# A cross-attention and feed-forward kernel on eight cores: the opening's PSUM banks and all engine orders rewritten

## The chip, the cores and the metric

The kernel runs on the eight cores of one Trainium2 chip. Each core is given 512 of the 4096 rows and works alone: no core waits for another. The metric is the device time in microseconds of the slowest core, as the median over runs. Inside a core five instruction streams run side by side and meet only at semaphores: TensorE (PE: matrix products and transposes), VectorE (DVE), ScalarE (ACT), GpSimd (POOL), and SyncE (SP), which here issues every DMA. Matrix results land in PSUM, which has eight banks; all other on-chip data lies in SBUF.

## The reference, cut to what matters

```python
x = x + _L0_xattn_ref(_layernorm(x), ctx_512, L0_xattn_Wq, L0_xattn_Wkv, L0_xattn_Wo)
    # 16 heads of 32; q = x Wq.T, k and v from 154 context rows; softmax; times Wo.T
x = x + _L0_ffn_ref(_layernorm(x), L0_ffn_W_fc, L0_ffn_W_proj)
    # y = relu(x W_fc.T)^2 W_proj.T with 2048 hidden columns, then five spike steps, summed, over 5
x = x + _L1_xattn_ref(_layernorm(x), ctx_512, ctx_512, ...)
    # one head of 512: q, k, v with biases, softmax over 154 scores, times v
x = x + _L1_ffn_ref(_layernorm(x), L1_ffn_CB, L1_ffn_SCB, L1_ffn_bias)
    # x CB.T, times SCB/127 by column, plus bias
```

x is (2, 2048, 512) and the context (2, 154, 256), all in fp32.

## The kernel before, in words

A core's 512 rows are four row tiles of 128 (t = 0 to 3). Products that need accuracy are made of three: both operands are split in a high part (fp32r) and the rest (fp32r), and `split_matmul` (L66 to L68) adds hi*hi, hi*lo and lo*hi. The high part of a weight is cast by ScalarE (`weight_hi`, L548), the rest is formed by GpSimd (`weight_lo`, L383), each weight tile being 128x512. Weights come through a ring of seven raw buffers: SyncE loads the j-th weight only once GpSimd has finished weight j-7, and GpSimd takes them in one fixed numbering.

The stages are:

- **Opening.** VectorE normalises each row tile (`normalised`, L858), with GpSimd forming the inverse deviation. TensorE transposes it (`rows_a`, L1257) into a PSUM bank from the table `psum_opening`; ScalarE takes the high part out (`rows_hi`), VectorE the rest (`rows_lo`, L873). TensorE also makes the keys of the first attention in two halves (`keys0_bank`, L1293), which ScalarE (`keys0_first`, L563) and VectorE (`keys0_second`, L891) move to SBUF, and the queries of the first four heads, in two halves of 256 rows (`first_queries`). Where TensorE has nothing to do it multiplies ones by ones (`warm`, L1252).
- **First attention.** Sixteen steps s (four groups of four heads, times four row tiles). A step is two score matmuls (`scores`, L1330) into two of the four banks of psum_rows: steps 0, 2, 4... into banks 0 and 1, steps 1, 3, 5... into 2 and 3 (`score_banks`). VectorE takes the maxima (L896), ScalarE the exponentials (`exponents`, L579), VectorE the inverse sums (L901), GpSimd normalises (L414). `scores(s)` waits for the exponentials of step s-2. Then come transposes, products with the values, and the output product.
- **Feed-forward.** `hidden(f)` makes one of 16 hidden blocks (12 matmuls of 512 columns), ScalarE and VectorE square and split it (`relu`, `square`, `hidden_hi`, `hidden_lo`), and `project(f, t)` adds it to the rows of tile t.
- **End.** Per row tile: five spike steps on VectorE (L987, L998), a turn (`turn`), scores, softmax (L660), the turn of the probabilities (`probs1_turned`, L1479 and L1481), the values, a residual, another turn, the last linear product and the store.

The order of the work on each engine is written out by hand as one list of calls per engine. An engine works strictly down its list, so an instruction that waits holds all that stand behind it.

In the kernel before `psum_opening` was tr0, tr1, tr0, tr1 (the two banks of psum_tr), and tiles 2 and 3 each waited until the tile two before had left its bank. The second half of the keys lay in bank 1 of psum_rows, which `scores(0)` overwrites, so `scores(0)` waited for ScalarE's and for VectorE's move of the keys.

## Time and profile before

| what | value |
|---|---|
| median of 2 runs | 201.94 us (201.77 to 202.1) |
| the profiled execution's own time | 201.63 us |
| its span on the slowest core (core 6) | 200.1 us |
| spans of the other seven cores | 197.1 to 198.6 us |
| PE busy, of the span of core 6 | 191.2 us (96%) |
| DVE, ACT, POOL busy | 115.6, 106.1, 99.1 us |
| PE on the chain that ended last | 88% |

An execution's time lies 1.53 us above the span of its slowest core (201.63 against 200.1). The page of the profile is that of core 6; each core can also be asked by itself, and core 0 (span 198.4 us) is used below for all that is alike on the cores 0 to 5 and 7. A row of instructions gives start, duration, engine, line, operation and, in brackets, how long the engine had been idle and who released it.

### The profile page before, as it was taken

The page shows a single profiled execution, that of the slowest core. Times are in us where ns is not written, and L with a number is a line of the kernel's source. Part 1 is how long each engine was busy: PE and PEld are TensorE (multiplying, and loading weights), DVE is VectorE, ACT ScalarE, POOL GpSimd, SP SyncE. Part 2 cuts the span into 40 slices and gives each one's busy share as a digit, 9 for nine tenths or more (in the row PEclk, how much of TensorE's full clock was granted, in tenths as well). Part 3 has the DMA queues.
Part 4 walks back from the last instruction along what each step waited for, and adds up shares of the span by engine and source line. Part 5 has one row for each costly group of instructions (what it writes and reads, how often), then busy time and mean ns, then how long its engine had stood idle before and what let it go on. Part 6 is the DMA issues. An engine that isn't in the chain of part 4 may idle for free.

```text
span 200.1 us, 4016 instructions; the slowest of 8 cores (197.1 to 200.1 us)
## 1 busy us (share of the span) xinstructions
PE 191.2 (96%) x1070; PEld 152.0 (76%) x1070; DVE 115.6 (58%) x214; ACT 106.1 (53%) x296; POOL 99.1 (50%) x130
## 2 busy tenths in 40 slices
PE   7589999999999999999999999999999999979994
PEld 7487777757666589988888888888888889957783
DVE  2665265686785467263923337444975697894462
ACT  2233888878595134276457172726460146756750
POOL 2562395484789080058729146843571046151480
PEclk9969999999999999999999999999999999999999
DMA  5899708000050007812451728350700000000014
GB/s 131 191 334 271 203 10 300 20 0 3 2 170 0 5 0 165 244 10 95 99 170 52 182 81 209 96 169 0 188 24 5 2 0 3 0 0 0 2 56 157
DMA packets 11653, 18.25 MB, mean 91 GB/s; under 512 B 1424, under 2 KB 4496, under 8 KB 11504
## 3 DMA queue, kind: packets, MB, share of 16 engines
q1 hardware_dynamic: 11632, 17.99, 31.7%
q8 instruction: 10, 0.16, 0.3%
q14 instruction: 11, 0.09, 0.2%
HBM read 16.68 MB, written 1.05 MB: 89 GB/s over the span
## 4 chain that ended last, share of the span: by engine, by line
PE 88%; DMA 4%; DVE 3%; issue 3%; SPq 1%; ACT 0%; DVEq 0%; ACTq 0%
PE psum_rows L66 11%; PE psum_rows L67 10%; PE psum_rows L68 10%; PE psum_rows L1330 5%; PE psum_tr L1342 5%; PE psum_o L66 5%; PE psum_o L67 4%; PE psum_o L68 4%; PE psum_q L66 4%; PE psum_q L68 4%; PE psum_q L67 4%; DMA wk_sb<-wk 4%; PE psum_tr L1257 3%; PE psum_q L1408 2%; PE psum_o L1359 2%
## 5 line engine op out<-in xcount | busy, mean ns | idle before, releaser
L383 POOL TENSOR_TENSOR fc_lo<-raw,fc_hi 128x512 fp32r<-128x512 f32 x20 | 26.6, 1337 | 31.4 <-ACT fc_hi L548 31.4
L383 POOL TENSOR_TENSOR pr_lo<-raw,pr_hi 128x512 fp32r<-128x512 f32 x16 | 23.3, 1459 | 13.2 <-ACT pr_hi L548 13.2
L579 ACT ACTIVATE exps<-psum_rows,minus_max 128x154 f32<-128x154 f32 x64 | 24.0, 398 | 7.3 <-DVE minus_max L896 6.3
L972 DVE TENSOR_TENSOR h_lo<-pt,h_hi 128x512 fp32r<-128x512 f32 x16 | 19.0, 1197 | 10.3 <-ACT h_hi L621 10.2
L414 POOL TENSOR_TENSOR probs<-exps,inv_sum 128x512 f32<-128x512 f32 x16 | 16.7, 1043 | 15.0 <-DVE inv_sum L901 14.6
L66 PE MATMUL psum_rows<-pr_hi,h_hi 128*128 128x512 f32 (+1 forms) x64 | 23.9, 374 | 0.0
L67 PE MATMUL psum_rows<-pr_lo,h_hi 128*128 128x512 f32 (+1 forms) x64 | 23.3, 364 | 0.0
L68 PE MATMUL psum_rows<-pr_hi,h_lo 128*128 128x512 f32 (+1 forms) x64 | 23.3, 363 | 0.0
L967 DVE SCALAR_TENSOR_TENSOR pt<-psum_o,pt 128x512 f32<-128x512 f32 x8 | 5.5, 688 | 15.8 <-ACT pt L615 15.8
L907 DVE COPY pt<-psum_tr 128x512 f32<-128x512 f32 x16 | 10.9, 687 | 6.3 <-PE psum_tr L1342 4.0
L987 DVE SCALAR_TENSOR_TENSOR x_rows<-psum_rows,spike_thr,x_rows 128x512 f32<-128x512 f32 x15 | 11.2, 749 | 5.4 <-PE psum_rows L68 4.6
L896 DVE TENSOR_REDUCE minus_max<-psum_rows 128x4 f32<-128x616 f32 x16 | 12.3, 794 | 3.0 <-PE psum_rows L1330 2.9
L548 ACT CAST fc_hi<-raw 128x512 fp32r<-128x512 f32 x20 | 12.3, 618 | 3.2 <-DMA raw<-weights 3.2
L579 ACT ACTIVATION_READ_ACCUMULATOR exps<-psum_rows,minus_max 128x1 f32 x64 | 13.7, 215 | 0.0
L66 PEld LDWEIGHTS psum_rows<-pr_hi,h_hi 128*128 128x128 f32 x64 | 12.1, 189 | 2.1 <-issue 0.4
L68 PEld LDWEIGHTS psum_rows<-pr_hi,h_lo 128*128 128x128 f32 x64 | 12.1, 188 | 2.0
L66 PE MATMUL psum_o<-xt_hi,fc_hi 128*128 128x512 f32 (+1 forms) x36 | 13.5, 374 | 0.1
L66 PE MATMUL psum_q<-xt_hi,fc_hi 128*128 128x512 f32 (+1 forms) x36 | 13.5, 374 | 0.0
L68 PE MATMUL psum_q<-xt_hi,fc_lo 128*128 128x512 f32 (+1 forms) x36 | 13.4, 371 | 0.0
L68 PE MATMUL psum_o<-xt_hi,fc_lo 128*128 128x512 f32 (+1 forms) x36 | 13.3, 371 | 0.0
L67 PE MATMUL psum_o<-xt_lo,fc_hi 128*128 128x512 f32 (+1 forms) x36 | 13.3, 371 | 0.0
L67 PE MATMUL psum_q<-xt_lo,fc_hi 128*128 128x512 f32 (+1 forms) x36 | 13.3, 370 | 0.0
(203 smaller groups left out, 479.2 us busy)
## 6 DMA issues: line engine op xcount, KB each, us to landing
raw<-weights SPq DMA_DIRECT2D x44, 256.0 KB, 4.0
x_rows<-x SPq DMA_DIRECT2D x4, 256.0 KB, 4.3
wq_sb<-wq SPq DMA_DIRECT2D x1, 1024.0 KB, 7.1
out<-x_rows SPq DMA_DIRECT2D x3, 256.0 KB, 2.1
wk_sb<-wk SPq DMA_DIRECT2D x2, 256.0 KB, 7.4
wv_sb<-wv SPq DMA_DIRECT2D x2, 256.0 KB, 8.1
wk_sb<-wk SPq DMA_DIRECT2D x1, 512.0 KB, 8.9
wv_sb<-wv SPq DMA_DIRECT2D x1, 512.0 KB, 10.7
```

Source lines behind the costliest of these rows:

```text
L66: nc.tensor.matmul(out, stat[0], mov[0], start=start, stop=False)
L67: nc.tensor.matmul(out, stat[0], mov[1], start=False, stop=False)
L68: return nc.tensor.matmul(out, stat[1], mov[0], start=False, stop=stop)
L383: nc.gpsimd.tensor_tensor(lo, raw[:, j % RAW_RING], hi.bitcast(F32), ALU.subtract).then_inc(w_lo_done, 1)
L414: nc.gpsimd.tensor_tensor(first, tile[:, :, 0:P], scale.to_broadcast([P, GH, P]), ALU.mult)
L548: nc.scalar.copy(weight(j)[0], raw[:, j % RAW_RING]).then_inc(w_hi_done, 1)
L579: ins = nc.scalar.activation(exps[:, s % 2, h * CTX:(h + 1) * CTX], score_banks(s)[:, h // 2, (h % 2) * CTX:(h % 2 + 1) * CTX], ACT.Exp, b ...
L896: nc.vector.tensor_reduce(minus_max[:, s % RING], score_banks(s).rearrange("p a (h c) -> p a h c", h=2), AX_X, ALU.max, negate=True).then_ ...
L907: nc.vector.tensor_copy(pt[:, b], probs_bank(g, b)).then_inc(pt_done_dve, 1)
L972: nc.vector.tensor_tensor(h_lo[:, f % HELD], hidden_rows[:, f % 3], h_hi[:, f % HELD].bitcast(F32), ALU.subtract).then_inc(h_lo_done, 1)
L987: nc.vector.scalar_tensor_tensor(out=x_rows[:, t], in0=psum_rows[:, t], scalar=spike_thr[:, t, n:n + 1], in1=x_rows[:, t], op0=ALU.is_gt, ...
L1330: mm = nc.tensor.matmul(score_banks(s)[:, two], q[heads, g, t * P:(t + 1) * P], keys0[heads, g].rearrange("p j n -> p (j n)"), start=True, ...
```

## The change

- `psum_opening` becomes tr0, tr1, psum_o, tr0. The third row tile has a bank of its own and waits for none to be emptied; the fourth goes to tr0 and waits for the first tile alone.
- The second half of the keys goes to bank 2 of psum_rows, which `scores(1)` overwrites. So `scores(0)` waits for ScalarE's move of the keys only, and `scores(1)` for VectorE's.
- `centred` (ScalarE, end stage) also waits for the square of the tile two before.
- The lists of all five engines are new. Each holds the same calls as before, but TensorE's has one more `warm`.

```diff
-    psum_opening = (psum_tr[:, 0], psum_tr[:, 1], psum_tr[:, 0], psum_tr[:, 1])
+    psum_opening = (psum_tr[:, 0], psum_tr[:, 1], psum_o[:], psum_tr[:, 0])
...
             if t >= 2:
                 act.wait_ge(tr_filled[n], t - 1)
+                act.wait_ge(squared_done[n], t - 1)
...
-                nc.vector.tensor_scalar(keys0[:, 2:4, j], psum_rows[:, 1, 0:2 * CTX].rearrange("p (g n) -> p g n", g=2),
+                nc.vector.tensor_scalar(keys0[:, 2:4, j], psum_rows[:, 2, 0:2 * CTX].rearrange("p (g n) -> p g n", g=2),
...
-            if t >= 2:
-                pe.wait_ge(tr_lo_done["a"], t - 1)
+            if t == T - 1:
+
+                pe.wait_ge(tr_lo_done["a"], 1)
             transpose_rows("a", t, xn, psum_opening[t])
...
             if s == 0:
                 pe.wait_ge(k_done_act, 2)
+            if s == 1:
+
                 pe.wait_ge(k_done_dve, 2)
...
         rows_a(0)
+        warm()
+        warm()
+        warm()
         rows_a(1)
+        warm()
         keys0_bank(0)
         rows_a(2)
-        warm()
-        warm()
         first_queries(0)
         keys0_bank(1)
-        warm()
         rows_a(3)
-        values0(0)
         scores(0)
         scores(1)
+        values0(0)
+        first_queries(1)
         queries(1, 0)
-        first_queries(1)
         queries(1, 1)
-        values0(1)
         queries(1, 2)
         scores(2)
```

On TensorE the program opens as follows before (xn is the normalised tile, wk0_sb the key weights, and L1252 the ones):

```order
L1252 MATMUL psum_rows<-ones 128x128 x15
L1257 MATMUL psum_tr<-ident,xn 128x128 x8
L1293 MATMUL psum_rows<-ctx_sb,wk0_sb 128x154 x4
L1257 MATMUL psum_tr<-ident,xn 128x128 x4
L1252 MATMUL psum_rows<-ones 128x128 x2
L66 MATMUL psum_q<-xt_hi,wq_hi 128x256
```

and as follows after the change, where lines from L1252 on have moved by one to four:

```order
L1253 MATMUL psum_rows<-ones 128x128 x15
L1258 MATMUL psum_tr<-ident,xn 128x128 x4
L1253 MATMUL psum_rows<-ones 128x128 x3
L1258 MATMUL psum_tr<-ident,xn 128x128 x4
L1253 MATMUL psum_rows<-ones 128x128
L1295 MATMUL psum_rows<-ctx_sb,wk0_sb 128x154 x4
L1258 MATMUL psum_o<-ident,xn 128x128 x4
L66 MATMUL psum_q<-xt_hi,wq_hi 128x256
```

Two of the ones products that stood between the third row tile and the first queries are gone (the third, between the second keys and the fourth row tile, too), and four stand ahead of the keys. On SyncE the first half of the key weights is now loaded ahead of the first query weight and the context, and the second half of the key weights behind the second query weight.

The next place is TensorE in the end stage, from the turn of tile 2 for its scores (xn) on; xd is tile 1 for the last product, probs1 the probabilities of tile 2. Before:

```order
L1257 MATMUL psum_tr<-ident,xn 128x128 x4
L66 MATMUL psum_rows<-v1_hi,pt1_hi 128x512
L67 MATMUL psum_rows<-v1_lo,pt1_hi 128x512
L68 MATMUL psum_rows<-v1_hi,pt1_lo 128x512
L1489 MATMUL psum_rows<-v1_rest,pt1_hi 128x512
L1474 MATMUL psum_q<-m,xc_t 128x154 x4
L1257 MATMUL psum_tr<-ident,xd 128x128 x4
L1479 MATMUL psum_q<-ident,probs1 128x128
```

After:

```order
L1493 MATMUL psum_rows<-v1_rest,pt1_hi 128x512
L1478 MATMUL psum_q<-m,xc_t 128x154 x4
L66 MATMUL psum_rows<-fc_hi,xt_hi 128x512
L67 MATMUL psum_rows<-fc_lo,xt_hi 128x512
L68 MATMUL psum_rows<-fc_hi,xt_lo 128x512
L1258 MATMUL psum_tr<-ident,xd 128x128 x4
L1483 MATMUL psum_q<-ident,probs1 128x128
```

One step of the last linear product of tile 0 (three matmuls) now stands between the scores of tile 2 and the turn of tile 1.

The third place is ScalarE in the feed-forward stage, after the change, around the cast of the weight of hidden block 11: the two L615 are the relus of the blocks 9 and 10, L621 splits block 7, and the first fc_hi is that weight.

```order
L548 CAST pr_hi<-raw 128x512
L615 ACTIVATE pt<-psum_q 128x512
L621 CAST h_hi<-pt 128x512
L548 CAST fc_hi<-raw 128x512
L548 CAST pr_hi<-raw 128x512
L615 ACTIVATE pt<-psum_o 128x512
L548 CAST fc_hi<-raw 128x512
```

Before, the same cast stood ahead of the relu of block 9 (the L615 here):

```order
L548 CAST pr_hi<-raw 128x512
L600 CAST v1_rest<-v1_rows 128x512
L621 CAST h_hi<-pt 128x512
L548 CAST fc_hi<-raw 128x512
L621 CAST h_hi<-pt 128x512
L548 CAST pr_hi<-raw 128x512
L615 ACTIVATE pt<-psum_q 128x512
```

So the cast now waits for TensorE to finish block 9. On TensorE the hidden blocks 6 to 13 come earlier among the projections than before. Between block 9 and block 11 there stand now block 10, one half projection and one whole one.

## Rows read from the trace of the kernel before

**Rows 1.** Spans and mean granted clock of cores 2 and 6

```profile
core 2: 198.6 us, clock 1.000
...
core 6: 200.1 us, clock 0.989
```

**Rows 2.** Stages of core 0: us, busy by engine, granted clock, DMA share, GB/s

```profile
16.90:60.00 43.10, 43.10 (x280) 28.69 (x280) 28.16 (x57) 33.92 (x147) 28.09 (x38) 1.00 0.37 102
...
176.00:180.00 4.00, 2.78 (x16) 1.94 (x14) 3.52 (x15) 2.96 (x7) 0.59 (x1) 1.00 0.00 0
```

**Rows 3.** The same view, opening of core 6, then one stretch of core 2

```profile
12.00:14.00 2.00, 2.00 (x12) 1.97 (x10) 0.87 (x3) 0.93 (x2) 0.95 (x4) 0.50 1.05 317
...
12.00:14.00 2.00, 2.00 (x19) 2.00 (x18) 0.96 (x3) 0.93 (x2) 0.84 (x4) 1.00 0.98 298
```

**Rows 4.** Waits of PE, core 6, then core 2: us in total, times, longest us

```profile
PE psum_tr L1257 <- DVE xn L858: 2.2, 2, 2.0
...
PE psum_rows L1293 <- DMA wk_sb<-wk: 0.8, 1, 0.8
...
PE psum_tr L1257 <- DVE xn L858: 1.9, 1, 1.9
```

**Rows 5.** Timeline of PE, core 0: start, us, instruction, idle before

```profile
10.81 1.29 PE L1293 MATMUL psum_rows<-ctx_sb,wk_sb 128*128 128x154 f32 x8 [1.44 <-DMA wk_sb<-wk]
11.94 0.60 PE L1257 MATMUL psum_tr<-ident,xn 128*128 128x128 f32 x4
12.38 0.61 PE L1252 MATMUL psum_rows<-ones 128*128 128x128 f32 x4
12.74 0.36 PE L66 MATMUL psum_q<-xt_hi,wq_hi 128*128 128x256 f32 x1
...
14.23 1.21 PE L1293 MATMUL psum_rows<-ctx_sb,wk_sb 128*128 128x154 f32 x8
15.28 0.38 PE L1252 MATMUL psum_rows<-ones 128*128 128x128 f32 x2
15.50 0.60 PE L1257 MATMUL psum_tr<-ident,xn 128*128 128x128 f32 x4
15.94 1.02 PE L1271 MATMUL psum_q<-wv_sb,ctx_sb 128*128 128x512 f32 x2
16.89 1.31 PE L1330 MATMUL psum_rows<-keys,q 64*128 64x308 f32 x8
...
21.05 1.02 PE L1271 MATMUL psum_q<-wv_sb,ctx_sb 128*128 128x512 f32 x2
...
22.14 0.39 PE L67 MATMUL psum_tr<-xt_lo,wq_hi 128*128 128x512 f32 x1
22.37 0.39 PE L68 MATMUL psum_tr<-xt_hi,wq_lo 128*128 128x512 f32 x1
22.69 1.31 PE L1330 MATMUL psum_rows<-keys,q 64*128 64x308 f32 x8
```

**Rows 6.** Timeline of DVE and POOL in the opening of core 0

```profile
12.21 0.69 DVE L848 BATCH_NORM_STATS2 stats<-x_rows 128x6 f32<-128x512 f32 x1 [0.71 <-DMA x_rows<-x]
...
14.46 0.55 DVE L858 TENSOR_SCALAR xn<-x_rows,mean_var,rstd 128x512 f32<-128x512 f32 x1 [1.28 <-POOL rstd L396]
15.62 0.98 DVE L891 TENSOR_SCALAR keys<-psum_rows,pair_mask 128x308 f32<-128x308 f32 x2 [0.62 <-PE psum_rows L1293]
16.53 1.28 DVE L873 TENSOR_TENSOR xt_lo<-psum_tr,xt_hi 128x512 fp32r<-128x512 f32 x2
```

**Rows 7.** Timeline of the end stage, core 0

```profile
175.14 1.29 PE L1474 MATMUL psum_q<-m,xc_t 128*128 128x154 f32 x8
...
177.04 0.63 PE L1257 MATMUL psum_tr<-ident,xd 128*128 128x128 f32 x4 [0.61 <-ACT xd L632]
...
178.27 0.30 PE L1479 MATMUL psum_q<-ident,probs 128*128 128x128 f32 x1 [0.60 <-ACT probs L660]
```

**Rows 8.** Groups by line (page of core 6): out<-in, count, busy us, mean ns

```profile
L383 POOL TENSOR_TENSOR fc_lo<-raw,fc_hi 128x512 fp32r<-128x512 f32 x20 | 26.6, 1337 | 31.4 <-ACT fc_hi L548 31.4
```

More of the change, by code:

```diff
@@ L692, in _ @@
         exponents(1)
-        weight_hi("wq", 2)
-        values0()
-        weight_hi("wq", 3)
+        weight_hi("wo", 0)
         exponents(2)
@@ L832, in _ @@
         softmax(3)
+        probs1_hi(3)
+        rows_d(2)
         unscaled(1)
[L834 removed]
+        unscaled(2)
         squared("d", 1)
[L836 to L837 removed]
+        centred("d", 3, xd)
         squared("d", 2)
[L839 removed]
+        rows_d(3)
         squared("d", 3)
[L841 removed]
         unscaled(3)
@@ L1067, in _ @@
         stats_a(2)
+        normalised(1)
         moments_a(2)
-        normalised(1)
         rows_lo("a", 0, psum_opening[0])
@@ L1108, in _ @@
         move_probs(1, 0)
+        maxima(11)
         inverse_sums(10)
-        rest1_parts()
-        maxima(11)
+        move_probs(1, 2)
         maxima(12)
-        attended_lo(0)
-        move_probs(1, 2)
         inverse_sums(11)
         move_probs(1, 3)
+        attended_lo(0)
+        values1()
+        maxima(13)
         inverse_sums(12)
-        maxima(13)
         move_probs(1, 4)
@@ L1292, in keys0_bank @@
                 for k in range(KC):
-                    mm = nc.tensor.matmul(psum_rows[:, bank, (g % 2) * CTX:(g % 2 + 1) * CTX],
+                    mm = nc.tensor.matmul(psum_rows[:, 2 * bank, (g % 2) * CTX:(g % 2 + 1) * CTX],
                                           wk0[:, k, g * P:(g + 1) * P], ctx_sb[:, k], start=(k == 0), stop=(k == KC - 1))
@@ L1539, in _ @@
         scores(3)
+        queries(1, 3)
         values0_rest()
-        queries(1, 3)
-        keys1(0)
+        values0(1)
         queries(2, 0)
@@ L1727, in _ @@
         scores1(2)
+        linear(0, 0)
         turn("d", 1)
         probs1_turned(2)
-        linear(0, 0)
         linear(0, 1)
+        linear(0, 2)
         turn("c", 3)
@@ L1735, in _ @@
         linear(1, 0)
+        linear(0, 3)
         linear(1, 1)
-        linear(1, 2)
         probs1_turned(3)
         turn("d", 2)
-        linear(0, 2)
+        linear(1, 2)
         values_out(3)
-        linear(0, 3)
         linear(2, 0)
-        linear(1, 3)
-        turn("d", 3)
         linear(2, 1)
         linear(2, 2)
+        turn("d", 3)
+        linear(1, 3)
         linear(2, 3)
@@ L1750, in _ @@
         linear(3, 1, 0)
+        linear(3, 2, 0)
         linear(3, 0, 1)
-        linear(3, 2, 0)
         linear(3, 1, 1)
```

508 lines of the change are left out of this document (253 added, 255 removed).

## The prediction

> **What bounds the kernel now.** I read the spans first, then the stages of one core, then its timeline where TensorE is not busy. The spans fall in two kinds: core 6 takes 200.1 us and core 2 198.6 [rows 1], like the other six (197.1 to 198.5, core 0 198.4). The metric is the slowest core, so the change must be read twice: what it does on every core, and what it does to the 1.5 us by which core 6 stands alone. The rows on stages show that TensorE is busy for all of 16.9 to 60 us on core 0, and that ScalarE is busy for 33.92 of those 43.1; idle time of TensorE is 1.2 us in 176 to 180 [rows 2]. The rest of it lies ahead of 10.8 us, where the last word is a DMA's: the keys' matmuls wait 1.44 us for their weights [rows 5]. From 10.81 us on TensorE is a full train. A change of order can then win only by taking work out of the train, by closing its gaps at the end, or by keeping the clock up.
>
> Core 6 is the odd one for its clock: in 12 to 14 us it was granted 0.50 of full speed (the lower of the two levels, 1.2 GHz) and issued 12 matmuls, where core 2 issued 19 at 1.00 (2.4 GHz) [rows 3]. Before it fell, TensorE of core 6 had stood idle for 2.0 us ahead of the second transpose and 0.8 us ahead of the keys [rows 4].
>
> **What the named part of the change is worth: nothing by itself.** The third row tile waited for its bank, but on core 0 it started at 11.94, when the eight matmuls of the keys ahead of it had been issued, and shows no idle time [rows 5]. Scores(0) waited for VectorE's move of the keys, which ended at 15.62 + 0.98 = 16.60, while TensorE came to it at 16.89 [rows 5, 6]. Neither wait ended last. They only permit another order, and the gain is that of the order.
>
> **Opening, step by step, on core 0.** The keys still start at about 10.8: the same bytes are loaded ahead of them, in another order (bounds: 10.5 to 11.3; I keep 10.8). The third tile follows at 11.94. Then four instructions of ones are gone: the queries start at 12.38 in place of 12.74, that is 0.36 earlier. They take 14.23 - 12.74 = 1.49, so the second keys start at 13.87 and end at 14.92 (1.05 to the next start [rows 5]). The fourth tile is now held by its data, not by TensorE: its normalised rows are ready at 14.46 + 0.55 = 15.01 [rows 6], with a tenth for the signal 15.1. It takes 0.44, so scores(0) starts at 15.55 in place of 16.89 and takes half of the 1.24 that the two steps take. Scores(1) now bears the wait for VectorE: the keys can be moved from 15.1 to 16.1, TensorE comes at 16.2, so the wait costs 0 to 0.2. Scores(1) ends at 16.8, values0(0) at 17.3. The second half of the queries needs the low parts of the last two tiles, which VectorE makes in 1.28 behind the keys, to 17.4: start 17.5, 1.49 long, then three query steps of 3 x 0.23 each, 2.1 together: scores(2) starts at 21.1 in place of 22.69 [rows 5]. That is 1.6 earlier, but the second values0, done by then before, is still owed: it cost 22.14 - 21.05 less one matmul of 0.23 = 0.86. Net gain **0.7**. It is about what the six ones instructions took out of the train weigh (0.36 + 0.22); bounds 0 (the data of the fourth tile come later) and 1.0.
>
> **First attention.** The calls are the same, so TensorE's work is unchanged. ScalarE is at 79% there [rows 2] and paces the scores, since scores(s) wait for the exponentials of s-2. Ahead of the first exponentials it now also casts the third and fourth query weights, in a pause that it had (its next start depends on the maxima, which VectorE can start only at 17.4, against 17.8 before: 16.53 + 1.28 [rows 6]). So ScalarE's chain runs 0.4 earlier and is 1.2 shorter, against TensorE's 0.7. I charge 0.2 for scores that come a tenth or two too early (bounds 0 and 0.9: the whole lead is given back and a little more).
>
> **Feed-forward.** Same work; a stall can come where blocks follow each other faster than their weights. GpSimd needs two passes of 1.3 for each block (20 rows of fc at 1337 ns [rows 8]), 2.7 in all, and a block is 12 x 0.23 = 2.8 of TensorE. The nearest place is block 11: its weight is now cast behind the relu of block 9. From the end of block 9 TensorE has block 10, half a projection and a whole one before it, 2.8 + 0.35 + 0.7 = 3.9. ScalarE needs about 0.3 for the signal, three casts or relus of 0.5, and GpSimd 1.3: 3.1. Margin 0.8, cost 0.
>
> **End stage.** The turn of tile 1 stood idle for 0.61, the turn of the probabilities for 0.60 [rows 7]. The chains behind them are unchanged: the scores end at 175.14 + 1.29 = 176.43, the residual's output is there at 177.04, the softmax at 178.27. A step of the last linear product (0.7, and 0.1 for the change of operand type) now fills the first gap wholly. Then the second is 178.27 - 176.43 - 0.8 - 0.5 = 0.5 in place of 0.60. Saved: **0.7**. Bounds: 0 (VectorE, which is busy for 3.52 of the 4.0 us there [rows 2], is late with the residual) and 1.2 (both gaps closed).
>
> **The clock.** Three ones products (0.22 each, 15.28 to 15.50 [rows 5]) now stand in the gap of 2.0 on core 6, and one more ahead of the keys. The idle time there falls from 2.8 to about 1.9 in two pieces of 1.3 and 0.6. Core 2 kept its clock with one piece of 1.9 [rows 3, 4]. So I expect no drop, and the slowest core is then one like core 2: 200.1 - 198.6 = **1.5** saved. The Trainium skill, "TensorE: Matmul & The Clock Gate", Part 1, says that the chip's look at the engine's activity is not tied to the kernel's start, so that one kernel meets its clock changes at different places; by that rule a drop may come for all the filling, and the sum would be 1.5 higher. This trace has cores 2 and 6 with nearly the same gaps and only one of them slowed, which agrees.
>
> **Sum**, against the profiled execution's 201.63: - 1.5 - 0.7 + 0.2 - 0.7 = -2.7, so 198.9. The median of the runs shown is 201.94, 0.3 above that execution, and nothing says which of the two the next median will be like; I take half of it: **199.1**.
>
> **Rivals.**
> - *One core still loses its clock* (0.20). For it: core 6 and core 2 differ by little [rows 3, 4], and the keys still wait for a DMA. Then 199.1 + 1.5 = 200.6.
> - *The opening's lead is lost to ScalarE or to data* (0.12): exponentials late for the scores, or a fourth tile later than 15.0. Then 199.1 + 0.9 = 200.0.
> - *The change does nothing* (0.05): no wait it names ended last. Then clock, opening and end stay: 201.3 to 201.9.
> - *Both gaps of the end close, the opening gains 1.0 and ScalarE costs nothing* (0.08, of which 0.04 lie below 197.9): 199.1 - 0.5 - 0.3 - 0.2 = 198.1, and 197.8 with keys that start 0.3 earlier.
> - *Slower: block 11 and those behind it wait for weights* (0.05). The cast is behind relu(9), and its raw load stands on SyncE behind one that waits for GpSimd. If the weight is ready 0.8 later than I reckon, every further tenth is a tenth of TensorE, and the ring hands the delay on to blocks 12 to 15. It decides from 2.8 us of stall in all, say 0.9 at each of four blocks, 3.6: 202.7. Against it: GpSimd stood idle for 31.4 us ahead of such passes [rows 8].
>
> **How the numbers follow.** The forecast has 0.50, with its own range 198.4 to 199.9. The lower end of the range, 198.2, leaves out most of the best case, and the upper, 201.2, takes in the clock rival with 0.6 for other terms and leaves out the case of no effect and the slow one. About 2% is what a measurement of this kernel can tell from no change: faster is below 197.9, slower above 206.0. Faster 0.04, same 0.94, slower 0.02 (a stall at every block).
>
> **What would show it.** Clock: no core under 0.995. Opening: scores(0) at 15.5 on a core like core 0, the fourth tile with a short wait for xn, and scores(2) at 21.1. End: the 0.61 gone, 0.5 left ahead of the turned probabilities. No wait of TensorE between 22 and 157. It is wrong if the keys start after 11.3, or if a core's span stays at 200.

## The result: slower by 0.6%, where a gain of 1.4% was forecast

The changed kernel takes 203.05 us (median of 43 runs, 201.81 to 226.96), the kernel before 202.07 (42 runs). The ratio is 1.0056, with a 95% interval of 1.0042 to 1.0070. The forecast was 199.1 and its range ended at 201.2. The profiled execution of the changed kernel took 202.78 us. Executions in which a whole die was slower (as in the one of 226.96), or that lie over 1.5% above the fastest, are left out of the ratios and of all counts below.

The first view again is that of the spans. It answers to [rows 1].

```profile
core 0: 199.8 us, clock 1.000
core 1: 200.9 us, clock 0.990
...
core 3: 199.4 us, clock 0.999
...
core 6: 200.6 us, clock 0.991
core 7: 200.2 us, clock 0.989
```

Three cores have a lower mean clock, where one had it before, and the five others take 199.4 to 199.9 us in place of 197.1 to 198.6. So there are two losses, and they must be kept apart: one that every core bears, and one of the clock. I use core 0 for the first, as in the prediction, and follow it from the front. This is TensorE's timeline on core 0, which answers to [rows 5].

```profile
11.36 1.29 PE L1295 MATMUL psum_rows<-ctx_sb,wk_sb 128*128 128x154 f32 x8 [1.91 <-DMA ctx_sb<-ctx_t]
12.48 0.60 PE L1258 MATMUL psum_o<-ident,xn 128*128 128x128 f32 x4
13.00 0.36 PE L66 MATMUL psum_q<-xt_hi,wq_hi 128*128 128x256 f32 x1
...
14.50 1.21 PE L1295 MATMUL psum_rows<-ctx_sb,wk_sb 128*128 128x154 f32 x8
16.44 0.63 PE L1258 MATMUL psum_tr<-ident,xn 128*128 128x128 f32 x4 [0.72 <-DVE xn L859]
17.00 1.31 PE L1334 MATMUL psum_rows<-keys,q 64*128 64x308 f32 x8
18.23 1.12 PE L1273 MATMUL psum_q<-wv_sb,ctx_sb 128*128 128x512 f32 x2
18.79 0.68 PE L66 MATMUL psum_o<-xt_hi,wq_hi 128*128 128x256 f32 x1
19.32 0.28 PE L67 MATMUL psum_o<-xt_lo,wq_hi 128*128 128x256 f32 x1
...
22.82 1.31 PE L1334 MATMUL psum_rows<-keys,q 64*128 64x308 f32 x8
```

The keys start at 11.36, past the bound of 11.3, and what they wait for is now the context, which the new order of loads brings last. The fourth tile starts at 16.44 and not at 15.1, because VectorE's `xn` is late by 0.72. Scores(0) start at 17.00 (forecast 15.55, before 16.89) and scores(2) at 22.82 (forecast 21.1, before 22.69). The whole lead of the opening is gone, and more: scores(2) come 0.13 later than before with the second `values0` (0.86 by the forecast's own price) still to be done.

Why `xn` is late stands in the timelines of VectorE and GpSimd of the same core, which answer to [rows 6].

```profile
12.55 0.68 DVE L849 BATCH_NORM_STATS2 stats<-x_rows 128x6 f32<-128x512 f32 x1
...
14.79 1.50 DVE L859 TENSOR_SCALAR xn<-x_rows,mean_var,rstd 128x512 f32<-128x512 f32 x1 [1.28 <-POOL rstd L396]
16.21 0.97 DVE L892 TENSOR_SCALAR keys<-psum_rows,pair_mask 128x308 f32<-128x308 f32 x2
```

```profile
14.74 1.27 POOL L383 TENSOR_TENSOR wq_lo<-raw,wq_hi 128x512 fp32r<-128x512 f32 x1
```

The pass began 0.05 behind a pass of GpSimd, and took 1.50 us. In [rows 6] the same pass took 0.55. It also began 0.33 later than there (14.79 against 14.46), after the statistics that VectorE takes of the rows had begun 0.34 later (12.55 against 12.21). The cause of the long pass is the new order: ScalarE casts the second query weight earlier, so GpSimd makes its low part just when VectorE normalises the last tile.

The same pair of rows stands once more, at 77 us, where the kernel before had no wait at all. First TensorE, then VectorE, then GpSimd, core 0 of the changed kernel:

```profile
77.19 0.60 PE L1258 MATMUL psum_tr<-ident,xn 128*128 128x128 f32 x4
77.63 1.22 PE L1412 MATMUL psum_q<-k_t,wq_sb 128*128 128x154 f32 x8
79.35 0.63 PE L1258 MATMUL psum_tr<-ident,xn 128*128 128x128 f32 x4 [0.51 <-DVE xn L867]
```

```profile
77.12 0.68 DVE L877 SCALAR_TENSOR_TENSOR xt_lo<-psum_tr,xt_hi 128x512 fp32r<-128x512 f32 x1
77.72 1.48 DVE L867 TENSOR_SCALAR xn<-x_rows,row_sum 128x512 f32<-128x512 f32 x1
```

```profile
77.65 1.27 POOL L383 TENSOR_TENSOR fc_lo<-raw,fc_hi 128x512 fp32r<-128x512 f32 x1 [1.94 <-ACT fc_hi L548]
```

In the kernel before, the last two turns (rows_b(2) and rows_b(3)) stood in a row behind both folded products (L1412 here), and VectorE's pass for the last of them, centred_b(3), ran early and with no GpSimd pass beside it (the last one ahead of it ended at 73.2 us):

```profile
76.75 0.48 DVE L866 TENSOR_SCALAR xn<-x_rows,row_sum 128x512 f32<-128x512 f32 x1
```

Now the pass begins at 77.72, takes 1.48 beside a GpSimd pass, and the last turn comes 79.35 - 77.63 - 1.05 = 0.67 late (1.05 is what the other folded products take from start to start). On the cores with full clock this wait is the same to 0.01.

In the end stage the waits moved. This is the list of TensorE's waits on core 0, which in the kernel before had 0.6 for `xd` and 0.6 for `probs` there [rows 7]:

```profile
PE psum_rows L1295 <- DMA ctx_sb<-ctx_t: 1.9, 1, 1.9
...
PE psum_tr L1258 <- DVE xn L859: 0.7, 1, 0.7
PE psum_q L1483 <- ACT probs L661: 0.7, 1, 0.7
PE psum_tr L1258 <- DVE xn L867: 0.5, 1, 0.5
PE psum_rows L66 <- DVE pt_hi L1024: 0.5, 1, 0.5
PE psum_rows L66 <- DVE xt_lo L877: 0.3, 1, 0.3
```

The 0.61 of the turn is closed, as forecast. The wait for the probabilities grew from 0.60 to 0.70, and the products that follow now wait 0.5 and 0.3 for VectorE. The two rows ahead of that wait show why it is 0.70 and not the forecast 0.5:

```profile
176.34 1.29 PE L1478 MATMUL psum_q<-m,xc_t 128*128 128x154 f32 x8
177.37 0.50 PE L66 MATMUL psum_rows<-fc_hi,xt_hi 128*128 128x512 f32 x1
```

The step of the last linear product starts 1.03 behind the start of the scores, and not 1.29, so it is done earlier, while the probabilities come when they did before: 3.14 behind the start of the scores (179.48 - 176.34), against 3.13 (178.27 - 175.14).

To place the loss I read three times on each undisturbed core: the start of the keys' first matmul, the start of the last turn of the middle normalisation (rows_b(3)), and the end of TensorE's last matmul. Medians over the cores of one profiled execution, in us:

| kernel | keys start | keys to rows_b(3) | rows_b(3) to TensorE's end | span |
|---|---|---|---|---|
| before | 10.57 | 66.95 | 117.69 | 198.3 |
| changed | 10.90 | 68.20 | 117.60 | 199.6 |

So every core loses about 0.3 by later keys and 1.25 up to rows_b(3), and behind that next to nothing moves.

A part of the time lies in no core's span. The forecast added 1.53 to the span of the slowest core, the distance of the one profiled execution before. Over the counted runs of the changed kernel this distance is 1.93 in the median (1.87 to 1.98), and 1.61 (1.49 to 1.71) over the 33 runs of the kernel before on chip A of the table below. So 0.3 us of the loss comes neither from a wait nor from the clock in any span. The run e12 below narrows down where it comes from.

**The clock.** The view by stretches of the changed kernel's core 6 (its granted clock is the third number from the end) answers to [rows 3]:

```profile
10.00:12.00 2.00, 0.86 (x4) 0.89 (x5) 0.78 (x2) 1.12 (x2) 0.69 (x1) 0.83 0.98 298
12.00:14.00 2.00, 2.00 (x11) 1.97 (x9) 1.24 (x3) 1.09 (x3) 0.93 (x3) 0.50 0.93 252
14.00:16.00 2.00, 2.00 (x16) 2.00 (x15) 1.38 (x1) 0.45 (x2) 1.86 (x3) 0.82 1.11 320
```

It was granted 0.50, the level of 1.2 GHz, after TensorE had stood idle for 0.75 and 1.43 us ahead of the keys. The prediction took the drop for something that one core of the kernel before had and that could be cured. The spans and clocks of many executions tell otherwise. I count a core as slowed where its mean clock lies under 0.997. The changed kernel has 98 slowed cores in 42 runs (2.3 in a run); the kernel before, run beside my experiments on five chips, has 212 in 134 runs (1.6 in a run, and 2.1 in the first 33). Only 24 of those 134 had none, 16 of them on one chip (C). A slowed core takes 1.4 to 1.8 us more (200.9 against 199.5 for the changed kernel, 200.1 against 198.3 for the one before in those 33). The clock is thus lost before and after the change nearly alike, and what sets the result is the loss that every core bears. The slowest core's span has a median of 201.1 us, against 200.2 on chip A, 0.9 more, and with the 0.3 outside the spans that makes 1.2, where the result's own pair of medians has 1.0.

How long TensorE stood idle does not by itself decide which core is slowed. In the changed kernel's profiled execution core 1 (first row) was slowed and core 2 (second row) kept 1.000:

```profile
11.57 1.47 PE L1295 MATMUL psum_rows<-ctx_sb,wk_sb 128*128 128x154 f32 x8 [2.04 <-DMA ctx_sb<-ctx_t]
11.30 1.29 PE L1295 MATMUL psum_rows<-ctx_sb,wk_sb 128*128 128x154 f32 x8 [2.02 <-DMA ctx_sb<-ctx_t]
```

It did not in the kernel before either. Core 2, which kept its clock, had beside the 1.9 us ahead of the second transpose [rows 4] a second piece of 0.9 ahead of the keys, and with it as much idle time as core 6 (2.0 and 0.8):

```profile
PE psum_rows L1293 <- DMA wk_sb<-wk: 0.9, 1, 0.9
```

### The profile page after: what moved, and what is told of

The parts are those of the page before. It is cut to its first block, busy times and chain, and to the rows that moved or that the text cites. A ratio compares the mean times of both kernels' runs of the same rounds, so it can differ in the third digit from the quotient of the medians.

```text
span 200.9 us, 4024 instructions; the slowest of 8 cores (199.4 to 200.9 us)
## 1 busy us (share of the span) xinstructions
PE 191.7 (95%) x1072; PEld 152.5 (76%) x1072; DVE 118.2 (59%) x214; ACT 106.2 (53%) x296; POOL 100.1 (50%) x130
## 3 DMA queue, kind: packets, MB, share of 16 engines
HBM read 16.68 MB, written 1.05 MB: 88 GB/s over the span
## 4 chain that ended last, share of the span: by engine, by line
PE 88%; DMA 4%; DVE 3%; issue 2%; SPq 1%; ACT 1%; DVEq 0%; ACTq 0%
PE psum_rows L66 10%; PE psum_rows L67 10%; PE psum_rows L68 10%; PE psum_rows L1334 5%; PE psum_tr L1346 5%; PE psum_o L66 5%; PE psum_o L68 4%; PE psum_o L67 4%; PE psum_q L66 4%; PE psum_q L67 4%; PE psum_q L68 4%; DMA ctx_sb<-ctx_t 4%; PE psum_tr L66 2%; PE psum_tr L68 2%; PE psum_tr L67 2%; PE psum_o L1359 2%
## 5 line engine op out<-in xcount | busy, mean ns | idle before, releaser
L383 POOL TENSOR_TENSOR fc_lo<-raw,fc_hi 128x512 fp32r<-128x512 f32 x20 | 27.5, 1375 | 28.3 <-ACT fc_hi L548 28.3
L383 POOL TENSOR_TENSOR pr_lo<-raw,pr_hi 128x512 fp32r<-128x512 f32 x16 | 22.6, 1411 | 21.4 <-ACT pr_hi L548 21.3
L973 DVE TENSOR_TENSOR h_lo<-pt,h_hi 128x512 fp32r<-128x512 f32 x16 | 17.4, 1094 | 6.7 <-ACT h_hi L621 6.7
L968 DVE SCALAR_TENSOR_TENSOR pt<-psum_q,pt 128x512 f32<-128x512 f32 x8 | 5.5, 688 | 15.7 <-ACT pt L615 15.7
L615 ACT ACTIVATE pt<-psum_o 128x512 f32<-128x512 f32 x8 | 4.8, 600 | 18.0 <-PE psum_o L68 18.0
L67 PEld LDWEIGHTS psum_rows<-pr_lo,h_hi 128*128 128x128 f32 x64 | 12.1, 189 | 1.9
```

What stands on the lines that cost most here:

```text
L67: nc.tensor.matmul(out, stat[0], mov[1], start=False, stop=False)
L383: nc.gpsimd.tensor_tensor(lo, raw[:, j % RAW_RING], hi.bitcast(F32), ALU.subtract).then_inc(w_lo_done, 1)
L968: nc.vector.scalar_tensor_tensor(out=hidden_rows[:, f % 3], in0=psum_fc[f % 2][:], scalar=0.0, in1=hidden_rows[:, f % 3], op0=ALU.max, op1 ...
L973: nc.vector.tensor_tensor(h_lo[:, f % HELD], hidden_rows[:, f % 3], h_hi[:, f % HELD].bitcast(F32), ALU.subtract).then_inc(h_lo_done, 1)
```

## The experiments

All runs, in the order of their chips (A to E; the kernel before ran on each). "Slowed" counts cores with a mean clock under 0.997 over all counted runs of the kernel, "full" is the median span of the other cores.

| run | chip | time us | before, same chip | ratio, 95% interval | slowed / runs | full |
|---|---|---|---|---|---|---|
| e1 | A | 203.04 | 201.84 | 1.0069 [1.0038, 1.0099] | 30 / 12 | 199.1 |
| e2 | A | 202.77 | 201.84 | 1.0037 [1.0016, 1.0059] | 25 / 12 | 199.3 |
| e3 | A | 203.00 | 201.84 | 1.0053 [1.0029, 1.0077] | 24 / 12 | 199.1 |
| e4 | A | 202.17 | 201.84 | 1.0025 [0.9999, 1.0050] | 9 / 12 | 199.2 |
| e5 | B | 203.46 | 201.89 | 1.0080 [1.0052, 1.0108] | 8 / 6 | 199.7 |
| e6 | B | 202.91 | 201.89 | 1.0041 [1.0007, 1.0075] | 7 / 12 | 199.1 |
| e7 | B | 202.36 | 201.89 | 1.0039 [1.0009, 1.0068] | 3 / 11 | 199.4 |
| e8 | B | 200.25 | 201.89 | 0.9918 [0.9903, 0.9933] | 0 / 5 | 198.4 |
| e9 | C | 201.69 | 200.90 | 1.0030 [1.0000, 1.0060] | 8 / 11 | 198.6 |
| e10 | C | 200.34 | 200.90 | 0.9979 [0.9951, 1.0008] | 0 / 12 | 198.0 |
| e11 | C | 201.71 | 200.90 | 1.0048 [1.0021, 1.0075] | 0 / 12 | 199.5 |
| e12 | C | 201.88 | 200.90 | 1.0025 [0.9991, 1.0060] | 17 / 11 | 197.9 |
| e13 | D | 200.17 | 201.47 | 0.9951 [0.9926, 0.9975] | 0 / 10 | 198.2 |
| e14 | D | 200.35 | 201.47 | 0.9960 [0.9937, 0.9983] | 0 / 12 | 198.0 |
| e15 | D | 200.12 | 201.47 | 0.9945 [0.9923, 0.9968] | 0 / 11 | 197.9 |
| e16 | D | 200.89 | 201.47 | 0.9978 [0.9957, 0.9998] | 0 / 11 | 198.6 |
| e17 | E | 200.63 | 201.92 | 0.9939 [0.9917, 0.9961] | 0 / 5 | 198.4 |
| e18 | E | 201.11 | 201.92 | 0.9964 [0.9950, 0.9978] | 0 / 12 | 198.7 |

The kernel before has 198.3, 198.2, 197.9, 197.9 and 198.2 as its full span on chips A to E, and 2.1, 2.2, 0.8, 1.2 and 2.2 slowed cores in a run. The ratio mixes both, so where a wait is in question I read the full span and the rows.

### Which part of the program: e1 and e2

Both take the changed kernel and put back the old order of one part on all engines. e1 does it for the opening: the loads up to values0(0), GpSimd up to weight_lo("wq", 1), ScalarE up to rows_hi("a", 3), VectorE up to rows_lo("a", 3), TensorE up to queries(1, 1). The first of its edits:

```diff
-        load_keys0(0)
         load_weight("wq", 0)
         load(ctx_sb, "ctx_t", ctx_loaded)
+        load_keys0(0)
```

> The changed kernel with the opening of the kernel before on all five engines (the loads up to values0(0), GpSimd up to weight_lo(wq,1), ScalarE up to rows_hi(a,3), VectorE up to rows_lo(a,3), TensorE up to queries(1,1)); banks and waits as changed. Theory O (the loss is in the opening: the keys start later, xn of the last tile takes 1.50 in place of 0.55, and the clock drops on more cores): about 202.0 us, ratio 1.000 to 1.002. Rival E (the loss is in the later order, at 76 us and in the end stage): stays at 202.9, ratio 1.004 to 1.006.

Full span 199.1: only 0.4 of the 1.2 came back, and the ratio did not fall. The opening is a part of the loss, not the whole of it.

e2 does it from the last projections on (TensorE from the step behind project(10, 3, 0), VectorE from the step behind spike(1, 4)).

> The changed kernel with the order of the kernel before from the last projections on (all engines). Theory E: the 0.5 of values_out and the 0.3 of linear go, the 0.61 of the turn comes back: -0.3 us, ratio 1.004. Theory O: no difference beyond 0.2 us, ratio 1.005 to 1.006.

Full span 199.3 against 199.5. From rows_b(3) to TensorE's end it takes 117.57 against 117.60, so the end stage is level. Opening and end together gave back 0.6 of 1.2; the rest had to lie between them, at 77 us.

### VectorE beside GpSimd: e3, e5 and e9

e3 moves one call of ScalarE:

```diff
         rows_hi("a", 1, psum_opening[1])
-        weight_hi("wq", 1)
         keys0_first()
         first_queries(0)
         rows_hi("a", 2, psum_opening[2])
+        weight_hi("wq", 1)
```

> The changed kernel with one call of ScalarE, weight_hi(wq,1), back behind rows_hi(a,2), so that GpSimd's low part of that weight comes after VectorE's normalisation of the last tile and not beside it. Theory P (the two stand in each other's way): normalised(3) takes 0.55 us and not 1.50, the fourth tile starts at about 15.5 and not 16.44 on core 0, scores(0) at about 16.2, and the time falls by 0.5 to 0.8 us (ratio 1.002 to 1.003). Rival (VectorE's 1.50 comes from something else, such as the loads): it stays 1.5 and the time too, ratio 1.0056.

VectorE's and GpSimd's timelines of core 0 in e3:

```profile
14.15 0.55 DVE L859 TENSOR_SCALAR xn<-x_rows,mean_var,rstd 128x512 f32<-128x512 f32 x1 [1.27 <-POOL rstd L396]
```

```profile
15.40 1.27 POOL L383 TENSOR_TENSOR wq_lo<-raw,wq_hi 128x512 fp32r<-128x512 f32 x1 [1.24 <-ACT wq_hi L548]
```

The pass is back at 0.55, the wait of the fourth tile is gone, and the full span falls by 0.4. The mechanism is shown. The median did not follow (203.00), because two cores in a run were still slowed and they set the time.

e5 keeps GpSimd's other pass off centred_b(3):

```diff
         rows_hi("b", 1, psum_tr[:, 1])
-        weight_hi("fc", 2)
         rows_hi("b", 2, psum_tr[:, 0])
+        weight_hi("fc", 2)
         weight_hi("pr", 1)
```

> The changed kernel with one call of ScalarE moved by one place: the cast of fc's third block behind rows_hi(b,2), so that GpSimd's pass on it no longer lies beside VectorE's centred_b(3). Theory P (VectorE's one-operand pass from SBUF takes about 1.0 us longer beside a GpSimd pass): that pass takes 0.48 and not 1.48 us, TensorE's wait of 0.51 at about 79 us ends, and the time is 0.5 us less on every core (ratio about 1.003; undisturbed cores 199.0). Rival (the 1.48 has another cause, or the train waits elsewhere instead): no change, ratio 1.005 to 1.006.

Half of this came true: centred_b(3) took 0.47 and rows_b(3) no longer waits. But the time did not fall (1.0080, where the changed kernel has 1.0056, and the intervals overlap). A new wait stands in TensorE's timeline of core 0, ten microseconds later:

```profile
89.27 0.47 PE L66 MATMUL psum_q<-xt_hi,fc_hi 128*128 128x512 f32 x1 [0.49 <-POOL fc_lo L383]
```

ScalarE's timeline of the same kernel says why:

```profile
87.10 0.62 ACT L548 CAST fc_hi<-raw 128x512 fp32r<-128x512 f32 x1 [2.42 <-DMA raw<-weights]
```

The raw weights pass through a ring of buffers, and a load starts when GpSimd has made the low part of an earlier one. GpSimd's pass was put back by 1.5 us (77.65 to 79.19), so the cast of the fifth block came at 87.10 in place of 84.80, and TensorE waited for it: 0.49 on core 0, 0.81 on core 3, 1.04 on core 4. This is my slower rival's mechanism, at the fifth block (block 4) and not at block 11.

e9 cures the same wait from the other side, on VectorE:

```diff
         residual1(3)
-        rows_lo("b", 1, psum_tr[:, 1])
         centred_b(3)
+        rows_lo("b", 1, psum_tr[:, 1])
```

> The changed kernel with VectorE's centred_b(3) ahead of rows_lo(b,1), so that it ends before GpSimd's pass on fc's third block begins, and that pass stays where it is. Theory P: the pass takes 0.48 us and not 1.48, TensorE's 0.51 at about 79 us goes, the weights of the fifth block are as early as in the changed kernel, so nothing comes back at 89 us: undisturbed cores 199.0 (199.5 - 0.5), ratio 1.003. Rival (the fifth block's weight waits in any case once TensorE is earlier): a wait for fc_lo at 89 us and undisturbed cores at 199.4.

Its VectorE, GpSimd and TensorE rows on core 0:

```profile
77.03 0.49 DVE L867 TENSOR_SCALAR xn<-x_rows,row_sum 128x512 f32<-128x512 f32 x1 [0.24 <-DVE x_rows L957]
```

```profile
77.24 1.42 POOL L383 TENSOR_TENSOR fc_lo<-raw,fc_hi 128x512 fp32r<-128x512 f32 x1 [1.94 <-ACT fc_hi L548]
```

```profile
78.38 0.63 PE L1258 MATMUL psum_tr<-ident,xn 128*128 128x128 f32 x4
```

Now VectorE is first: it takes 0.49, and GpSimd's pass 1.42 in place of 1.27. The turn no longer waits, and no wait comes at 89 us. From the keys to rows_b(3) it is 67.50 where the changed kernel has 68.20. So this step costs 0.7 us of every core, and one call moved by one place gives it back.

Over the profiled cores of all kernels here, the normalising pass of the opening took 0.53 to 0.56 us in each of 465 cases with no GpSimd pass of weights beside it. The Trainium skill, "SBUF — State Buffer", Who interferes with whom, says that VectorE in a mode that uses both of its ports and GpSimd exclude each other for a whole instruction, and that the one issued first wins. The traces agree on who wins: behind GpSimd VectorE took 1.50 and 1.48, ahead of it 0.49. They do not quite bear out that nothing overlaps: the pass of 1.50 ended 0.28 behind GpSimd's (16.29 against 14.74 + 1.27 = 16.01), and alone it takes 0.55.

### The loads and the clock: e4, e6, e7, e8 and e11

e4 puts back the old order of loads alone:

```diff
         load_rows(2)
-        load_keys0(0)
         load_weight("wq", 0)
         load(ctx_sb, "ctx_t", ctx_loaded)
+        load_keys0(0)
         load_rows(3)
-        load_weight("wq", 1)
         load_keys0(1)
+        load_weight("wq", 1)
```

> The changed kernel with the loads' order of the kernel before up to values0(0): the first query weight and the context ahead of the keys' weights. Theory L (the context, which now lands last, holds the keys and leaves one idle stretch ahead of them): keys start at about 10.8 on core 0, fewer cores lose their clock, time down by 0.4 to 1.0 us (ratio 1.001 to 1.004). Rival (other parts of the opening set the end): no more than 0.2 us, ratio 1.005 to 1.006.

The keys started at 10.12 in the median of the full cores (11.07 on core 0), slowed cores fell to 9 in 12 runs, and the time lies 0.9 us below the 203.05 of the changed kernel. The full span moved by 0.3 only: a core whose keys come earlier waits for the normalised rows behind them. Most of this gain is the clock.

e6 joins e3, e4 and e5.

> The changed kernel with three edits: the loads' order of the kernel before up to values0(0), the cast of the second query weight back behind rows_hi(a,2), and the cast of fc's third block behind rows_hi(b,2). Theory (the three losses found add up): undisturbed cores at 198.4 (199.5 - 0.3 - 0.4 - 0.5 = 198.3), slow clock on about one core in eight or less, median 201.2 us, ratio 0.996 to 0.998. Rival (they overlap, and what is left is the order of the attention itself): undisturbed cores stay at 199.0, ratio 1.000 to 1.002.

The full span is 199.1, as the rival said, and the reason is the wait that e5 had brought: 0.8 for `fc_lo` on core 0. Of the theory the clock came true (7 slowed cores in 12 runs), the 201.2 us did not.

e7 is e6 with five more ones products ahead of the keys.

```diff
         warm()
+        warm()
+        warm()
+        warm()
+        warm()
+        warm()
         keys0_bank(0)
```

> The kernel of e6 with five more ones products (0.22 us each, 1.1 in all) ahead of the keys. Theory C (TensorE's idle time ahead of the keys is what lets the clock fall): no core, or one in a run of ten, with a lower clock; undisturbed cores within 0.2 us of e6; median 0.3 to 0.8 us below e6. Rival (the clock falls for something else, such as the whole start being thin): as many cores drop as in e6, and the products cost up to 0.5 us.

Three cores in 11 runs were still slowed, which neither theory had. The view by stretches of the one in the profiled execution, core 5, shows where:

```profile
84.00:88.00 4.00, 3.29 (x14) 2.19 (x13) 0.06 (x1) 0.54 (x2) 0.00 (x0) 1.00 0.60 161
88.00:90.00 2.00, 0.37 (x2) 0.35 (x3) 1.32 (x2) 2.00 (x5) 1.52 (x2) 1.00 0.03 9
90.00:94.00 4.00, 4.00 (x13) 3.11 (x12) 2.85 (x4) 1.76 (x4) 1.78 (x12) 0.60 0.29 66
```

Its weight came late enough for TensorE to stand idle for 2.3 us up to 89.6, and behind that idle time, in the middle of the kernel, the clock fell to 1.2 GHz (0.60 is the mean of the stretch). The core took 202.3 us, 2.9 more than the 199.4 of the full cores. The opening of this core kept its clock. So the drop is not a matter of the start. Nor is such a stretch sure to bring it: core 7 of the same execution stood idle for 2.7 us for the same weight and kept 1.000. The other two slowed cores lay in executions without a profile.

e8 gives the kernel before ten more ones products: four ahead of rows_a(1) and six ahead of the keys.

```diff
         rows_a(0)
+        warm()
+        warm()
+        warm()
+        warm()
         rows_a(1)
+        warm()
+        warm()
+        warm()
+        warm()
+        warm()
+        warm()
         keys0_bank(0)
```

> The kernel before with ten more ones products in its two gaps: four ahead of rows_a(1), six ahead of the first half of the keys. Theory C: from 2.1 cores with a lower clock in a run to at most 0.3; the median goes from 201.8 to about 200.5 us (runs of the kernel before without such a core take 200.4), ratio 0.993. Rival: the clock falls as often, ratio 1.000 to 1.003.

No core was slowed in the five counted runs, and 200.25 us is 0.8% below the kernel before, the largest gain of this study. Its keys start at 10.96, against 10.57: the ones products cost the full cores 0.2 us (198.4 against 198.2), and the time falls by 1.6 all the same.

e11 gives the changed kernel ten of them (two and eight).

> The changed kernel with ten more ones products and nothing else: two ahead of rows_a(1), eight ahead of the first half of the keys, where TensorE stands idle for 1.3 to 2.0 us. Theory C (the idle time there is what lets the clock fall): from 2.3 cores with a lower clock in a run to at most 0.3, median from 203.0 to about 202.0 (its runs without such a core), ratio 1.000. Rival: as many as before, ratio 1.005 to 1.008.

Again none was slowed, in 12 runs. The full span stays at 199.5, so the time lands at 201.71, and beside a kernel before with few slowed cores on that chip (0.8 in a run) the ratio stays 1.0048. Taken together, the nine runs of seven kernels with the added products and without a late weight (e8, e10, e11, e13 to e18) had no slowed core in 90 executions, 720 spans. That the idle time in these two gaps, ahead of rows_a(1) and ahead of the keys, lets the clock fall is shown; what decides which core is hit, and when, is not.

### The named part alone: e12

```diff
-    psum_opening = (psum_tr[:, 0], psum_tr[:, 1], psum_tr[:, 0], psum_tr[:, 1])
+    psum_opening = (psum_tr[:, 0], psum_tr[:, 1], psum_o[:], psum_tr[:, 0])
```

With it come the second keys in bank 2 and the split waits, as in the change; the orders are the old ones.

> The kernel before with the named part of the change alone, in the old order: third row tile into psum_o, second keys into bank 2, the wait for VectorE's keys moved to scores(1). Theory N (those waits never ended last): ratio 1.000, within 0.2%, undisturbed cores 198.2. Rival (the named part has a cost or a gain of its own, such as scores(0) starting earlier by 0.2): 0.998 or 1.002.

The full span is 197.9 in both, so inside the spans theory N holds. The interval takes in 1. But the time lies 1.84 us above the slowest span (1.78 to 1.96), against 1.59 (1.48 to 1.66) for the kernel before on that chip, so the rival had a point: the named part costs 0.25 us outside the spans. All kernels bear this out. Those with the old banks and waits (the kernel before on five chips, e8, e13) have medians of 1.52 to 1.61, all others 1.82 to 1.93. Which of the edits of e12 brings it, and by what, no run shows. It had more slowed cores than the kernel before on that chip (1.5 in a run against 0.8), while on the four other chips the kernel before itself had 1.2 to 2.2; whether the banks have any part in that stays open.

### What the new order is worth: e10 and e13 to e18

e10 takes out of the changed kernel all that was found: the loads of e4, the cast of e3, centred_b(3) of e9, and five more ones products.

> The changed kernel with the loads' order of the kernel before up to values0(0), the cast of the second query weight behind rows_hi(a,2), centred_b(3) ahead of rows_lo(b,1), and five more ones products ahead of the keys. If all found losses are independent: undisturbed cores 197.9, hardly a core with a lower clock, median 199.7 us, ratio 0.989, below the kernel of e8. Rival (the order of the attention or the weights give it back): undisturbed cores 198.8 or more, 200.8 us, ratio 0.995.

No wait of TensorE is left between the scores and 175 us, and yet the full span is 198.0, level with the kernel before on that chip (197.9). In e10 the forecast for the opening can be read on its own. TensorE's timeline of core 0:

```profile
13.74 1.21 PE L1295 MATMUL psum_rows<-ctx_sb,wk_sb 128*128 128x154 f32 x8
14.79 0.60 PE L1258 MATMUL psum_tr<-ident,xn 128*128 128x128 f32 x4
15.32 0.79 PE L1334 MATMUL psum_rows<-keys,q 64*128 64x308 f32 x4
16.26 0.79 PE L1334 MATMUL psum_rows<-keys,q 64*128 64x308 f32 x4 [0.15 <-DVE keys L892]
21.55 1.31 PE L1334 MATMUL psum_rows<-keys,q 64*128 64x308 f32 x8
```

The keys started at 10.74 (10.8 forecast). Scores(0) at 15.32 (15.55 forecast), scores(1) with a wait of 0.15 (0 to 0.2 forecast), scores(2) at 21.55 (21.1 forecast). Of the 0.45, 0.33 is the first product behind values0(0): in the changed kernel it takes 19.32 - 18.79 = 0.53 until the next, and I had counted the 0.20 of the opening's first (13.00 to 13.20).

The last six runs compare the orders stage by stage, all with the clock kept up. e13 is e8 again, e14 is e10 again, e15 is e14 with the old end, e16 is e14 with the old opening (and its ten ones products).

> The kernel of e8 again (the kernel before with ten more ones products), as the yardstick on this chip for the three that follow: ratio 0.992, no core with a lower clock.

> The kernel of e10 again, on the same chip as e13. If the new order gains what was forecast for the opening (0.7) and the end stage (0.7), it is 1.2 to 1.4 us below e13, ratio 0.985. If the order gains nothing (the stages of e10 and e8 differ by -0.17 up to rows_b(3) and by +0.06 behind it), it is within 0.3 us of e13.

> The kernel of e14 with the old order from the last projections on. If the end stage's new order gains 0.7: 0.7 us above e14. If its two new waits (0.5 and 0.3) give the closed gap of 0.61 back: within 0.2 us of e14, or 0.2 below.

> The kernel of e14 with the old opening on all engines up to queries(1,1), with the ten ones products of e13 in its gaps. If the new opening gains 0.7: 0.7 us above e14. If it gains nothing: within 0.3 us of e14.

e17 is the new opening with the old order behind it, e18 is e14 with the old attention.

> The opening of e14 on all engines up to queries(1,1) (the changed kernel's, with the old loads' order, the cast put back and five more ones products) and behind it the order of the kernel before, loads included; banks and waits as changed. If the new opening is worth its 0.5 us (e14 against e16) in the old order too: 0.4 to 0.5 us below e13, 199.7 us or a ratio 0.002 below that of e13 on one chip (0.993). If the attention of the old order gives it back: as e13, ratio 0.995.

> The kernel of e14 with the old order of TensorE, ScalarE, VectorE and GpSimd in the attention (from queries(1,1) to rows_b(3)), new order ahead of it and behind it, loads as in e14. If the new attention costs the missing 0.5: 0.5 us below e14, ratio 0.994 where e14 has 0.996, TensorE's time from the keys to rows_b(3) 66.3 in place of 66.8. If the feed-forward stage costs it: no change there, as e14.

The stage times, read as in the table of before and after (medians of eight cores):

| kernel | opening, attention, end | time us | keys to rows_b(3) | rows_b(3) to end |
|---|---|---|---|---|
| e13 | old, old, old | 200.17 (D) | 66.91 | 117.67 |
| e16 | old, new, new | 200.89 (D) | 67.19 | 117.77 |
| e14 | new, new, new | 200.35 (D) | 66.77 | 117.74 |
| e15 | new, new, old | 200.12 (D) | 66.79 | 117.50 |
| e17 | new, old, old | 200.63 (E) | 66.69 | 117.68 |
| e18 | new, old, new | 201.11 (E) | 66.73 | 118.24 |

The new opening takes 0.2 (e17 against e13) to 0.4 us (e14 against e16) out of the way to rows_b(3). The new attention costs 0 to 0.3 (e14 against e18, against e17, and e16 against e13). The new end costs 0.2 (e14 against e15; in e2 it was 0.03). They cancel: the slowest span has a median of 198.6 us in e13 and of 198.55 in e14. The 0.2 us by which the time of e14 lies above that of e13 is the time outside the spans (1.83 against 1.57), that is, the cost of the named part. e18 loses 0.5 behind rows_b(3), where the old attention meets the new feed-forward order (0.3 of it is a pause between two products at 79.3 and 79.7 on core 0, the rest I did not follow), so its time says nothing on the attention; its entry for the stage does, with 66.73 against 66.77 of e14, where 66.3 had been expected if the new attention cost 0.5. Against their expectations: e13 repeats e8 and reached 0.995 and not 0.992, beside a kernel before with 1.2 slowed cores in a run in place of 2.2; e14 and e15 came out as their no-gain cases; e16 lies 0.5 above e14, between its two cases; e17 has 0.994, between its two. Where the attention loses can be added up from TensorE's starts in e8 and e10, each the median of eight cores: ones products -0.59, turned probabilities -0.30, scores +0.46 (two more steps stand alone, 0.72 each where two in a row take 1.24, which makes 0.2, and 0.15 is the wait of scores(1)), all others together +0.26; in all -0.17.

**The fastest.** e8 and e13 (one kernel), e15 and e17 all lie 0.5 to 0.8% below the kernel before, and their intervals overlap. The simplest of them is the kernel before with ten more ones products. It beats both kernels. By the slowest span e15 is ahead (198.3 against 198.6 for e13), and it gives that back outside the spans.

## Why the prediction was wrong, by its own steps

- *What bounds it, and the named part.* Right inside the spans: TensorE is a full train from the keys on, and banks and waits alone leave the full span at 197.9 (e12). Wrong outside them: the sum took the 1.53 above the slowest span as fixed, and it grew by 0.25 with the named part alone and by 0.3 in the changed kernel.
- *Clock, -1.5: the first step that failed.* I took one core of one execution for the whole case. The slowed cores come 1.6 times in a run before and 2.3 times after. The step also rested on a misread row: core 2 kept its clock not with one piece of 1.9 but with 1.9 and 0.9, as much in all as core 6. So its trace gave no ground to expect that 1.9 us would be safe. The idle piece ahead of the keys was forecast at 0.6 for core 6 and measured 1.43 there (1.2 to 2.0 on seven of the cores), since the keys came later. The cure was of the right kind, only too small: with ten more products no core was slowed (e8, e11).
- *Opening, -0.7: failed in two places.* The keys started at 11.36, outside the bound, for a context that lands last; I had reasoned that the same bytes are loaded, and overlooked that the last of them decides. The fourth tile was 1.3 late: VectorE's pass took 0.95 more and began 0.33 later. The row for that pass stood in front of me: GpSimd's cast moved to where it collides with it, and I had priced the pass at the 0.55 of a free one. With both cured the step is worth 0.2 to 0.4 (e17, e16), as the product behind values0(0) was under-counted by 0.33.
- *First attention, +0.2.* The size is right (0 to 0.3 for the whole attention) by luck, for the reason is not: no score came too early, but two more steps of them stand alone.
- *Middle normalisation: no step at all.* I went from the attention to the feed-forward with "same work", and so missed the 0.7 at rows_b(3). The rival list had no case for a VectorE pass.
- *Feed-forward, 0.* Right for the changed kernel. The margin is thin at the fifth block, not at the twelfth: 1.5 us later, and TensorE waits 0.5 to 1.0 (e5).
- *End stage, -0.7.* The gap of 0.61 closed as forecast; what was late next was not only the softmax. The probabilities kept 0.70 (0.5 forecast, with the length of the scores counted as 1.29 where the next product starts after 1.03), and VectorE's `pt_hi` and `xt_lo` cost 0.5 and 0.3. Measured: -0.1 from rows_b(3) to the end, and +0.2 by e15.

Together: the miss is 203.05 - 199.1 = 3.95. Of it 0.4 lies outside the spans (1.93 against 1.53), and 3.5 in the span of the slowest core. The steps inside it make more: 1.5 for the clock, 1.4 for opening and attention (0.3 + 0.6 lost where 0.5 was to be gained), 0.7 at rows_b(3) and 0.6 of the end stage, 4.2 in all. They are read from medians of the undisturbed cores, while the time follows the slowest core, so they do not add up to the last half microsecond.

The rule of the Trainium skill that I had weighed, "TensorE: Matmul & The Clock Gate", Part 1, that the chip's look at the activity is not tied to the kernel's start, fits the result better than the step I believed: by it a drop may come at another place in each execution. The traces agree, since the slowed cores change from run to run and cores with 2.04 and 2.02 us of idle time fared differently. That a drop may come for all the filling held for the four products of the change, and not for ten.

## What to carry to other kernels

Before a step of VectorE is moved, look at what GpSimd does in that stretch, and price the pass at its time beside a GpSimd pass, not at its best row. Read the clock of all cores over many executions before crediting a change with it, compare the time less the slowest span as well as the spans, and if cores are slowed behind an idle stretch, fill that stretch with more dummy products than seem needed. A list of waits that ended last tells what a change can save; what stands second in each place, which was VectorE in three of four here, tells what it will get.

## What was new about the hardware

- A drop of the clock can follow a single idle stretch of TensorE in mid-kernel: on core 5 of e7 it came behind 2.3 us up to 89.6, after some 75 us of a nearly full train. A late weight then costs its wait and 1.2 GHz behind it. But core 7 of the same execution stood idle for 2.7 us there and kept its clock.
- A one-operand pass of VectorE over 128x512 fp32 took 0.48 us alone and 1.48 when it began 0.07 us behind a GpSimd pass, but 0.49 when it began 0.2 ahead of one. The opening's pass, 0.55 alone, took 0.55 when it began 0.11 ahead of a GpSimd pass (core 0 of e2) and 1.55 when it began together with one (core 4 of e12). A tenth of a microsecond of order decides over 1.0 us.
- The same kernel had between 0.8 and 2.2 slowed cores in a run on five chips, with medians from 200.90 to 201.92. Where one core of eight sets the time, the share of such cores moves a ratio by 0.5%. Whether it belongs to the chip or to the hour, these runs do not show.
- A kernel's time can grow by 0.25 us outside every core's span, as with the banks and waits of e12. A sum of spans and waits alone does not see it.
